# Adjacency rows stored per partition instead of per transfer, in a graph layer on eight cores

### What is the reference?

```python
h_item = item_feat @ W_item.T + b_item                 # 10000 x 128
h_user = maximum(layernorm(x), 0) @ W_user.T + b_user  # 10000 x 128
out    = x + relu(adj @ h_item + h_user)               # adj is 10000 x 10000, float32
```

### What was edited?

In the memory of the chip the adjacency was one block per transfer: 128 rows (one per partition), each padded to a multiple of 64 columns, one behind the other, and block behind block. Now it is one two-dimensional tensor with 128 rows of 104960 columns (419840 bytes); in each row the partition's pieces of all transfers lie side by side, each padded to a multiple of 512 columns. A transfer reads a slice of columns of it. The host fills the tensor accordingly; transfers, their order, sizes and waits are as before.

```diff
 def pitch(cols):
-    return -(-cols // 64) * 64
+    return -(-cols // 512) * 512
 
-BLOCK_AT = [sum(P * pitch(load_cols(load)) for load in range(n)) for n in range(N_LOADS + 1)]
+COL_AT = [sum(pitch(load_cols(load)) for load in range(n)) for n in range(N_LOADS + 1)]
 
...
-                source = adj_blocks[BLOCK_AT[load]:BLOCK_AT[load + 1]].rearrange("(p c) -> p c", p=P)[:, 0:cols]
+                source = adj_rows[:, COL_AT[load]:COL_AT[load] + cols]
                 at = raw_at(pieces[0])
                 sp.dma_start(a_ring[:, at:at + cols], source).then_inc(a_in[load % A_UNITS], 16)
...
-        blocks = np.zeros(BLOCK_AT[-1], f)
+        stored = np.zeros((P, COL_AT[-1]), f)
...
-            block = blocks[BLOCK_AT[load]:BLOCK_AT[load + 1]].reshape(P, -1)
-            block[:, :load_cols(load)] = np.concatenate(parts, axis=1)
+            stored[:, COL_AT[load]:COL_AT[load] + load_cols(load)] = np.concatenate(parts, axis=1)
```

More of the change, by code:

```diff
@@ L165, in columns, with build @@
     return [tensor[:, end - w:end] for end, w in zip(ends, widths.values())]
-def build(nc, adj_blocks, adj_tail, x_rows, item_groups, first_cols, w_user_t, b_rows, out):
+def build(nc, adj_rows, adj_tail, x_rows, item_groups, first_cols, w_user_t, b_rows, out):
     ctx = ExitStack()
@@ L602 @@
         own = {
-            "adj_blocks": blocks,
+            "adj_rows": stored,
             "adj_tail": adj_t[whole:],
@@ L609 @@
     nc = bacc.Bacc("TRN2", target_bir_lowering=False, num_devices=CORES)
-    names = ("adj_blocks", "adj_tail", "x_rows", "item_groups", "first_cols", "w_user_t", "b_rows")
+    names = ("adj_rows", "adj_tail", "x_rows", "item_groups", "first_cols", "w_user_t", "b_rows")
     args = [nc.dram_tensor(k, in_maps[0][k].shape, F32, kind="ExternalInput").ap() for k in names]
```

### What did one profiled run look like?

The page is one execution under the profiler, slowest core; times in us unless marked ns, Lnnn a source line. Parts: engine busy times, 40 slices in busy tenths (PEclk is TensorE's granted clock), DMA queues, the critical chain, the costliest instruction groups (busy, mean ns, idle before and its releaser), DMA issues.

```text
span 180.6 us, 2412 instructions; the slowest of 8 cores (178.6 to 180.6 us)
## 1 busy us (share of the span) xinstructions
PE 167.3 (93%) x896; PEld 140.9 (78%) x896; DVE 143.4 (79%) x147; ACT 110.9 (61%) x105; POOL 0.7 (0%) x6
## 2 busy tenths in 40 slices
PE   6659979999996899999899996999999999999994
PEld 5548858788885888887688885788888888888883
DVE  3258997789999779666779991998779899997692
ACT  3143848498668365635586865466566787776650
POOL 1000000000000000000000000000000000000000
PEclk9966999999999999999999999999999999999999
DMA  4999999999999999999999999999999999999922
GB/s 130 239 309 334 338 330 324 339 334 350 337 339 343 330 339 348 321 326 322 343 350 327 345 350 340 312 330 351 341 348 311 336 317 328 341 299 336 346 108 86
DMA packets 10459, 56.79 MB, mean 314 GB/s; under 512 B 1184, under 2 KB 1728, under 8 KB 6992
## 3 DMA queue, kind: packets, MB, share of 16 engines
q1 hardware_dynamic: 10448, 56.64, 94.0%
HBM read 56.00 MB, written 0.64 MB: 314 GB/s over the span
## 4 chain that ended last, share of the span: by engine, by line
DMA 48%; PE 37%; DVE 4%; SPq 4%; issue 3%; ACT 3%; DVEq 0%
DMA a_ring<-adj_blocks 36%; PE sums L480 33%; DMA item_ring<-item_groups 11%; PE h_ps L473 4%; DVE low_ring L392 3%; ACT high_ring L329 2%; SPq L296 2%; DVE h_low L384 1%; ACT user_t L361 1%; SPq L303 1%; SPq L302 0%; SPq L286 0%; SPq L299 0%; DVE xo L401 0%; SPq L298 0%
## 5 line engine op out<-in xcount | busy, mean ns | idle before, releaser
L392 DVE TENSOR_TENSOR low_ring<-a_ring,high_ring 128x1250 fp32r<-128x1250 f32 (+3 forms) x81 | 111.3, 1410 | 21.9 <-ACT high_ring L329 21.6
L329 ACT ACTIVATE high_ring<-a_ring 128x1250 fp32r<-128x1250 f32 (+3 forms) x81 | 94.8, 1206 | 53.8 <-DMA a_ring<-adj_blocks 53.7
L480 PE MATMUL sums<-high_ring,h_high 128*128 128x512 f32 (+1 forms) x234 | 60.6, 366 | 3.8 <-ACT high_ring L329 3.8
L480 PE MATMUL sums<-low_ring,h_high 128*128 128x512 f32 (+1 forms) x234 | 59.2, 361 | 2.1 <-DVE low_ring L392 2.0
L480 PE MATMUL sums<-high_ring,h_low 128*128 128x512 f32 (+1 forms) x234 | 59.3, 360 | 0.0
L480 PEld LDWEIGHTS sums<-high_ring,h_high 128*128 128x128 f32 x234 | 39.1, 193 | 11.0 <-issue 4.8
L480 PEld LDWEIGHTS sums<-low_ring,h_high 128*128 128x128 f32 x234 | 38.7, 192 | 11.0 <-DVE low_ring L392 4.2
L480 PEld LDWEIGHTS sums<-high_ring,h_low 128*128 128x128 f32 x234 | 39.0, 193 | 7.1
L473 PE MATMUL h_ps<-first,item_ring 128*128 128x128 f32 x144 | 18.2, 277 | 3.3 <-DMA item_ring<-item_groups 3.3
L473 PEld LDWEIGHTS h_ps<-first,item_ring 128*128 128x128 f32 x144 | 17.0, 192 | 4.3 <-issue 3.9
L377 DVE TENSOR_TENSOR h_sum<-h_ps,first 128x768 f32<-128x768 f32 x13 | 12.4, 954 | 8.1 <-PE h_ps L473 8.0
(11 more groups left out here) (31 smaller groups left out, 18.6 us busy)
## 6 DMA issues: line engine op xcount, KB each, us to landing
a_ring<-adj_blocks SPq DMA_DIRECT2D x27, 1250.0 KB, 21.2
a_ring<-adj_blocks SPq DMA_DIRECT2D x18, 625.0 KB, 9.4
item_ring<-item_groups SPq DMA_DIRECT2D x12, 384.0 KB, 20.8
a_ring<-adj_blocks SPq DMA_DIRECT2D x6, 512.0 KB, 7.8
xr<-x_rows SPq DMA_DIRECT2D x1, 640.0 KB, 11.6
first<-first_cols SPq DMA_DIRECT2D x1, 528.0 KB, 3.5
out<-xo SPq DMA_DIRECT2D x2, 256.0 KB, 2.2
a_ring<-adj_blocks SPq DMA_DIRECT2D x1, 339.0 KB, 7.0
```

The source lines that it names most:

```text
L329: nc.scalar.activation(ring(high_ring, HIGH_UNITS, i), raw(i), ACT.Copy).then_inc(high_done, 1)
L392: nc.vector.tensor_tensor(ring(low_ring, LOW_UNITS, i), raw(i), ring(high_ring, HIGH_UNITS, i).bitcast(F32), ALU.subtract).then_inc(low_do ...
L480: return nc.tensor.matmul(sums[b][:, 0:WIDTHS[b]], weights[:, at:at + HID], moving[:, lo:hi], start=start, stop=stop)
```

### How long did it take before?

| what | value |
|---|---|
| time, median of 3 runs | 183.04 us (182.72 to 183.25) |
| the profiled execution, its own time | 182.39 us |
| its span (the slowest core), and all cores | 180.6 us, 178.6 to 180.6 us |
| PE busy | 167.3 us (93%) |
| DVE busy | 143.4 us (79%) |
| ACT busy | 110.9 us (61%) |
| moved by DMA | 56.79 MB in 10459 packets, mean 314 GB/s |
| mean granted clock, by core | 0.981 to 0.991 |

### What was predicted before the run?

The prediction took the stream of loads and TensorE to bind almost at once. With the rate kept at about 335 GB/s, nothing was added or removed: 183.2 us (183.04 with scatter), range 181.0 to 188.0.

### What happened to the run time?

Slower: a run takes 2.2% more time than it did.

The changed kernel is slower: the ratio to the kernel before is 1.0223, with a 95% interval of 1.0182 to 1.0265, which is about 187.0 us (1.0223 x 182.89 us, the median of four runs of the kernel before, one more than above). The plain median of its own four runs, 189.13 us, is higher because in two of them one die (four of the eight cores) was disturbed, so that the ratio rests on the other two, 186.32 and 187.95 us.

The account below looks back on a forecast made before the run.

Parts of the forecast that it names:

- the likeliest case: Whole kernel: nothing added and nothing removed, so 183.2 us, which is 183.04 with measurement scatter; within 0.3% had chance 0.34.
- What binds: Where the change acts, the stream of loads and TensorE bind almost at once; the q1 queue fills 94.0% of the span.
- The side of the stream: Adjacency loads: a stream slower by 2% lands its last piece about 3.4 us later and costs about 1.5 us.
- the side of TensorE: A stream faster by 2% removes at most part of TensorE's 5.7 us idle (20 to 120 us), estimated 1 to 2 us.
- the rows spread over memory about as evenly as before, and the rate stays at about 335 GB/s: Adjacency loads: both row pitches, 10,240 and 419,840 bytes, are odd multiples of 2,048, so the rate was expected to stay.
- The rival that came true: Adjacency loads: rows over 54 MB lose one block's locality, rate falls 4%, time near 188 us; slower overall had chance 0.38.
- The late stock of finished pieces: In front of TensorE late on: a small stock of finished pieces absorbs an estimated 2 us of a slower stream.
- the largest chance: Whole kernel: slower got 0.38, against 0.34 for within 0.3% and 0.28 for faster.
- the sum itself: Whole kernel: no byte moved and no descriptor removed, instructions and waits kept, so nothing added or removed: 183.2 us.
- The upper end: Top of the forecast range, 188.0 us, beside the rival of lost locality that ends near 188 us.
- the open term: DMA rate of the adjacency stream: expected to stay at about 335 GB/s, with changes of 2% either way and 4% slower considered.

### Why the time came out slower than the likeliest case forecast

The main cause of the measured outcome (ratio 1.0223, 1.0182 to 1.0265) is the exact distance that the change happens to put between the rows of one transfer, 419840 bytes. At this distance the stream of adjacency runs slower. It is neither the new layout as such nor the larger distance as such. With all transfers side by side and 403456 bytes from row to row the kernel took 1.0018 times the time before (0.9999 to 1.0037); the same program with 399104, only 4352 fewer, took 1.0264 times (1.0227 to 1.0301).

- **What binds.** The forecast said that the stream of loads and TensorE bind almost together. The side of the stream held: engines, packets and bytes stayed the same, only the rate fell, and the time followed it. No run made the stream faster, so the side of TensorE stays untested.
- **The step that failed: "the rows spread over memory about as evenly as before, and the rate stays at about 335 GB/s".** It was argued from both distances, 10240 and 419840 bytes, being odd multiples of 2048. The mean rate of the eight cores fell from 339.1 to 332.5 GB/s (20 to 60 us), from 337.1 to 332.4 (100 to 140 us) and from 328.0 to 307.2 (140 to 170 us). So the likeliest case, 183.2 us, was wrong: the time came to about 187.0 us. Being an odd multiple of 2048 does not decide: 419840, 534528 and 944128 bytes all are, and with them the ratio was 1.0223, 1.0045 and 1.0132.
- **The rival that came true, with the wrong reason.** The forecast named loss of locality over 54 MB as the way to a slower time, near 188 us, from a rate 4% lower. The time came near it, but spreading over 54 MB is not what costs: rows 534528 bytes apart cover 68 MB and lose 0.45%. That the number came near is luck: up to 170 us a core received 2.4% less (1.34 of 55.6 MB), not 4%, and nothing of it was swallowed.
- **The late stock of finished pieces.** The forecast held that TensorE had about 2 us of finished pieces ahead of it, which would swallow part of a slower stream; at 2.4% that left 2.1 us (2.4% of 170 us, less 2). The runs show almost none of it. ScalarE began to round the last piece at 172.6 to 174.3 us on the eight cores before and at 174.7 to 178.7 us after, 4.1 us later on average, and the spans grew by 3.9 us on average. The stock was read from TensorE's small waits in the trace before (0.4 us after 115 us), but such waits tell that data came in time, not by how much.
- **Range and chances.** The range of 181.0 to 188.0 us held the time, and slower had the largest chance, 0.38, though the sum itself stood at no change. The upper end that held it came from the rival whose reason was wrong, so it held in part by luck. The rate was the open term, and nothing in the trace before could give it.

The loss is shared out about as the bytes are. With only the 27 large transfers (two tiles each, 69% of the adjacency) in the new layout the ratio was 1.0122 (1.0077 to 1.0168), with only the 27 small ones 1.007 (1.0034 to 1.0106). Padding to 512 columns alone cost nothing (0.9991, 0.9964 to 1.0017), nor did three transfers side by side, 30720 bytes from row to row (0.9985, 0.9964 to 1.0006).

What stays open is which bits of the distance decide, and what in the memory they select. Both long distances that cost little, 403456 and 534528, were chosen to step by 10240 bytes in their low 17 bits, as the block does; no long distance with other low bits came out fast. With 944128 bytes, which has the low 19 bits of 419840, the ratio was 1.0132 (1.0103 to 1.0161): slow, but not as slow. That certain rows then meet in the same part of the memory is a guess that no run here tested directly. A longer row also makes each core's tensor larger and can move it in memory, and no run changed that alone; the size gives no order, though: with 51.5 and 53.7 MB the kernel was slow (1.0264 and 1.0223), with 52.0 and 54.2 MB it was not (1.0018 and 0.9991).

### What carries over to other kernels?

In a kernel whose DMA queue is full on all cores, the distance between the rows of a transfer is a tuning value of its own: packets and bytes can be the same and the time differ by 2.5%. When a new layout is slower, try other row lengths with unused columns before giving it up. Here 4352 bytes more took the ratio from 1.0264 to 1.0018, but 20736 bytes more left it at 1.0223; what worked, twice, was a length whose low bits step as the old, fast layout does. How it shows in a trace is a lower rate at an unchanged median packet time: add up over the windows what each core has received less. A count of slow packets alone misleads, since one slow kernel (944128 bytes, 1.0132) had no more of them over 1000 ns than the kernel before, 1.9%.

### What did the runs show of the hardware?

- The loss depends on the exact distance between rows and not steadily on its size: 399104, 403456, 419840, 534528 and 944128 bytes gave 1.0264, 1.0018, 1.0223, 1.0045 and 1.0132. None is a power of two. The Trainium skill, "DMA: Bandwidth & Descriptors", section "Latency and other measured facts", reports large power-of-two pitches as slow and advises to pad the pitch by a few KiB. One pair of runs here agrees with the advice (4352 bytes more took 1.0264 to 1.0018), and another shows that not every padding helps (20736 bytes more, 1.0223). No run here has a power-of-two distance; these runs add that a distance far from any power of two can be slow as well.
- The distance leaves the median packet alone: 376 ns for 10,000 bytes in the kernel before and with each of these five distances. The tail grew clearly in two of the slow kernels: 4.7% of these packets over 1000 ns at 399104 bytes and 3.1% at 419840, against 1.9% in the kernel before and 1.7% at 403456. With 944128 bytes, also slow, it stayed at 1.9%.
